# V as the stationary operand in a windowed attention layer, two heads on the two column halves of TensorE

### What does this kernel compute?

```python
# q, k, v: 8 heads of 64; windows of 128 rows; each sees itself and the one before (256 keys)
sim = jnp.einsum('bhwid,bhwjd->bhwij', bq, bk)
sim = jnp.where(mask, -jnp.finfo(sim.dtype).max, sim)
attn = jax.nn.softmax(sim, axis=-1)
out = jnp.einsum('bhwij,bhwjd->bhwid', attn, bv)
...
o = o.transpose(0, 2, 1, 3).reshape(b, n, INNER)   # INNER = 512
x = x + o @ wo
h = shift_token(x)                                  # then layer norm
a, g = jnp.split(h @ w1 + b1, 2, axis=-1)
x = x + (a * jax.nn.gelu(g, approximate=False)) @ w2 + b2
```

### What does the change do?

- `weigh` is one call for all eight heads. V (128 keys by the 64 columns of one head) is the stationary operand and the transposed probabilities (128 keys by 128 rows) are the moving one. The result lies transposed in OB: an even head on partitions 0 to 63, an odd head on 64 to 127. The inner loop alternates between the two.
- `transpose_o` is gone. The inverse row sums are written out over the 64 columns of each head (`rinv` is 128x512, made by one reciprocal of the broadcast `rowsum`, ahead of `rope_products` of k in VectorE's list), transposed on TensorE (`spread_rinv`, into ACC), copied out by ScalarE, and multiplied onto the transposed OB.
- `oT_high` and `oT_low` read the product in the same step instead of OB in the next.
- The order changes: `weigh` stands after `spread_rinv`, ahead of the hidden chunks in even steps and behind two of them in odd steps; `transpose_qk(x, 0)` stands ahead of the last hidden chunk; `pT_out(2)` and `pT_out(3)` stand ahead of `hidden_in`.

```diff
 ...
         rowsum = sb("rowsum", [P, HEADS])
-        rinv = sb("rinv", [P, HEADS])
+        rinv = sb("rinv", [P, INNER])
         pT = sb("pT", [P, OT, 4, P])
 ...
         ysq = o_sb
+        oT_f = o_sb[:].rearrange("p h d -> p (h d)")
         bcT = qT[:].rearrange("p c t -> p (c t)")[0:D_STATE, 0:2 * P]
 ...
                 ins.then_inc(S["hT_psum"], 1)
-
-            def transpose_o(w):
-                pe.wait_ge(S["o_norm"], START + w + 1)
-                for c in range(OT):
-                    ins = nc.tensor.transpose(OB[:, c * P:(c + 1) * P],
-                                              o_sb[:, 2 * c:2 * c + 2, :].rearrange("p h d -> p (h d)"), ident[:])
-                ins.then_inc(S["oT_psum"], 1)
 
 ...
 
-                def weigh(hp):
-                    pe.wait_ge(S["pT_sb"], START + 4 * w + hp + 1)
-                    if hp == 0:
-                        pe.wait_ge(S["v_sb"], START + x)
-                        pe.wait_ge(S["x1_done"], START + w)
-                    for hh, h in enumerate(pair_heads(hp)):
+                def spread_rinv():
+
+                    pe.wait_ge(S["rinv_done"], START + w + 1)
+                    if ffn:
+                        pe.wait_ge(S["x2_done"], START + 4 * (16 * b + i - 1) + j)
+                    for c in range(OT):
+                        ins = nc.tensor.transpose(ACC[:, c * P:(c + 1) * P],
+                                                  rinv[:, c * P:(c + 1) * P], ident[:])
+                    ins.then_inc(S["rinvT_psum"], 1)
+
+                def weigh():
+                    pe.wait_ge(S["pT_sb"], START + 4 * w + OT)
+                    pe.wait_ge(S["v_sb"], START + x)
+                    pe.wait_ge(S["x1_done"], START + w)
+                    for c in range(OT):
                         for s in range(2):
                             slot = (0, QW - 1)[s] if j == 0 else j - 1 + s
-                            ins = nc.tensor.matmul(OB[:, h * HD:(h + 1) * HD], pT[:, hp, 2 * hh + s, :],
-                                                   V[:, slot, h * HD:(h + 1) * HD], start=(s == 0), stop=(s == 1))
-                    if hp == OT - 1:
-                        ins.then_inc(S["attn_psum"], 1)
+                            for r in range(2):
+                                h = 2 * c + r
+                                hp, hh = 2 * (h // 4) + h % 2, (h % 4) // 2
+                                ins = nc.tensor.matmul(OB[r * HD:(r + 1) * HD, c * P:(c + 1) * P], V[:, slot, h * HD:(h + 1) * HD],
+                                                       pT[:, hp, 2 * hh + s, :], start=(s == 0), stop=(s == 1))
+                    ins.then_inc(S["attn_psum"], 1)
 
 ...
                 if ffn:
+                    pe.wait_ge(S["rinvT_sb"], START + w)
                     earlier_downs()
 ...
                 project(x, 0, Q_BANK[:], "q_proj")
-                weigh(0)
                 if ffn and j % 2 == 0:
+                    pe.wait_ge(S["pT_sb"], START + 4 * w + 1)
                     transpose_hidden(f)
-                    probs_T(2)
-                    probs_T(3)
-                    weigh(1)
-                    weigh(2)
+                probs_T(2)
+                probs_T(3)
+                spread_rinv()
+                if j % 2 == 0:
+                    weigh()
+                if ffn:
                     if j == 0:
                         pe.wait_ge(S["rest_ready"], START + 3 * (2 * b + ((i - 1) >> 3)) + 2)
+                    pe.wait_ge(S["pT_sb"], START + 4 * w + 2)
                     hidden_chunk(f, c0)
-                else:
-                    weigh(1)
-                    probs_T(2)
-                    probs_T(3)
-                    if ffn:
-                        hidden_chunk(f, c0)
-                    weigh(2)
-                if ffn:
                     hidden_chunk(f, c0 + 1)
-                weigh(3)
+                if j % 2:
+                    weigh()
                 project(x, 2, S_BANK[3][:], "v_proj")
                 transpose_qk(x, 1)
+                transpose_qk(x, 0)
                 if ffn:
                     hidden_chunk(f, c0 + 2)
-                transpose_qk(x, 0)
                 pe.wait_ge(S["kT_sb"], START + x + 1)
 ...
                     load_xT(b, i + 1, j - 2, y)
-                transpose_o(w)
 
 ...
             def oT_high(w):
-                act.wait_ge(S["oT_psum"], START + w + 1)
-                nc.scalar.activation(oT[0][:].rearrange("p c t -> p (c t)"), OB[:], ACT.Copy).then_inc(S["oT_hi"], 1)
+                act.wait_ge(S["o_norm"], START + w + 1)
+                act.wait_ge(S["wo_out"], START + w)
+                nc.scalar.activation(oT[0][:].rearrange("p c t -> p (c t)"), oT_f, ACT.Copy).then_inc(S["oT_hi"], 1)
 
 ...
 
-                if j or ffn:
-                    oT_high(w - 1)
                 exps(0)
 ...
                 squares_q(x)
+                pT_out(2)
+                pT_out(3)
                 if ffn and j % 2 == 0:
 ...
                     hidden_in(f)
-                pT_out(2)
-                pT_out(3)
+                act.wait_ge(S["rinvT_psum"], START + w + 1)
+                nc.scalar.activation(rinv[:], ACC, ACT.Copy).then_inc(S["rinvT_sb"], 1)
                 if ffn:
 ...
                     gg_high(f, c0 + 1)
+                qT_out(x)
+                if ffn:
                     gelu(f, c0 + 2)
-                qT_out(x)
+                oT_high(w)
                 xT_high(y)
 ...
                 f = 2 * (16 * b + last)
-                oT_high(64 * b + 4 * TRIPS - 1)
                 for h in range(2):
 ...
                 dve.wait_ge(S["oT_hi"], START + w + 1)
-                V_.tensor_tensor(oT[1][:].rearrange("p c t -> p (c t)"), OB[:],
+                V_.tensor_tensor(oT[1][:].rearrange("p c t -> p (c t)"), oT_f,
                                  oT[0][:].rearrange("p c t -> p (c t)").bitcast(F32), ALU.subtract).then_inc(S["oT_lo"], 1)
 ...
                 row_max(0)
-                if j or ffn:
-                    oT_low(w - 1)
                 row_max(1)
 ...
                 sum_squares(x, 1)
+                dve.wait_ge(S["exp_done"], START + 4 * w + 4)
+                V_.reciprocal(rinv[:].rearrange("p (h d) -> p h d", d=HD), rowsum[:].unsqueeze(2).to_broadcast([P, HEADS, HD])).then_inc(S["rinv_done"], 1)
                 rope_products(x, (j + 1) % 2, 1, "mulk")
 ...
                     gate(f, c0)
-                dve.wait_ge(S["exp_done"], START + 4 * w + 4)
-                V_.reciprocal(rinv[:], rowsum[:]).then_inc(S["rinv_done"], 1)
                 if ffn:
 ...
                 dve.wait_ge(S["attn_psum"], START + w + 1)
-                dve.wait_ge(S["rinv_done"], START + w + 1)
-                V_.tensor_tensor(o_sb[:], OB[:].rearrange("p (h d) -> p h d", d=HD),
-                                 rinv[:].unsqueeze(2).to_broadcast([P, HEADS, HD]), ALU.mult).then_inc(S["o_norm"], 1)
+                dve.wait_ge(S["rinvT_sb"], START + w + 1)
+                V_.tensor_tensor(oT_f, OB[:], rinv[:], ALU.mult).then_inc(S["o_norm"], 1)
                 if j == QW - 1:
 ...
                     gate(f, c0 + 2)
+                oT_low(w)
 
 ...
                 f = 2 * (16 * b + last)
-                oT_low(w)
                 xT_low(66 * b + 65)
 ...
                 dve.wait_ge(S["bias_added"], START + f)
```

More of the change, by code:

```diff
@@ L219, in macaron_program @@
             xT_psum xT_hi xT_lo q_proj k_proj v_proj qT_psum kT_psum qT_sb kT_sb scores probsT_psum attn_psum
-            oT_psum oT_hi oT_lo wo_out x1_done sq_done ss_done rope_q rn_clip rn_done k_ready mulq mulk fold_done
+            rinvT_psum rinvT_sb oT_hi oT_lo wo_out x1_done sq_done ss_done rope_q rn_clip rn_done k_ready mulq mulk fold_done
             k_sum max_done negmax exp_done pT_sb v_sb rinv_done o_norm
```

### What did one profiled run look like?

The page is one execution under the profiler, slowest core; times in us unless marked ns, Lnnn a source line. Parts: engine busy times, 40 slices in busy tenths (PEclk is TensorE's granted clock), DMA queues, the critical chain, the costliest instruction groups (busy, mean ns, idle before and its releaser), DMA issues.

```text
span 3773.8 us, 76176 instructions
## 1 busy us (share of the span) xinstructions
PE 3308.5 (88%) x23334; PEld 2914.9 (77%) x23334; DVE 2618.6 (69%) x8232; ACT 2212.0 (59%) x5059; POOL 1937.3 (51%) x1954
## 2 busy tenths in 40 slices
PE   1999999999999999488777776999999999999998
PEld 0788888888888888455545555888888888888887
DVE  4667666766666677388888885766776766667764
ACT  1667777766776777222222224777777776777774
POOL 2455555545555555344444444555555555555554
PEclk9999999999999999788888887999999999999999
DMA  6011101101111101100000003010011010111111
GB/s 209 18 38 31 31 31 31 33 30 31 31 35 37 31 31 34 54 13 29 18 18 19 18 18 119 29 31 31 31 36 34 31 33 28 34 31 33 33 31 39
DMA packets 174657, 138.79 MB, mean 37 GB/s; under 512 B 25179, under 2 KB 171206, under 8 KB 174534
## 3 DMA queue, kind: packets, MB, share of 16 engines
q1 hardware_dynamic: 168144, 136.77, 11.6%
q10 hardware_dynamic: 6390, 0.81, 0.1%
HBM read 83.00 MB, written 46.14 MB: 34 GB/s over the span
## 4 chain that ended last, share of the span: by engine, by line
PE 62%; DVE 14%; issue 11%; ACT 8%; POOL 3%; DMA 1%; SPq 1%; DVEq 0%; POOLq 0%; ACTq 0%
PE SC L462 11%; PE QK L462 10%; PE TP L462 10%; PE OB L601 9%; PE OB L462 3%; PE VB L462 3%; PE SC L581 3%; ACT probs L894 3%; PE SC L589 2%; PE TP L581 2%; PE QK L482 1%; PE TP L589 1%; DVE by_sin L1088 1%; DVE sq_sums L1100 1%; PE VB L758 1%
## 5 line engine op out<-in xcount | busy, mean ns | idle before, releaser
L894 ACT ACTIVATE probs<-probs,neg_maxima,inv_norm 128x256 f32<-128x256 f32 x1024 | 606.5, 594 | 96.6 <-DVE neg_maxima L1177 92.2
L601 PEld LDWEIGHTS OB<-V,pT 128*128 128x128 f32 x4096 | 503.7, 193 | 93.3 <-ACT pT L901 84.5
L601 PE MATMUL OB<-V,pT 128*128 128x64 f32 x4096 | 517.5, 273 | 63.4 <-ACT pT L901 63.4
L1614 POOL TENSOR_TENSOR gg_lo<-gf,gg_hi 128x256 fp32r<-128x256 f32 x384 | 282.7, 736 | 514.7 <-ACT gg_hi L881 514.4
L462 PE MATMUL SC<-hT_hi,w_hi 128*128 128x256 f32 x1024 | 316.6, 309 | 37.5 <-DVE hT_lo L1138 37.2
L1144 DVE SCALAR_TENSOR_TENSOR gf<-SC,small,gl 128x256 f32<-128x256 f32 x256 | 123.3, 482 | 283.4 <-ACT gl L875 283.4
L462 PE MATMUL SC<-hT_lo,w_hi 128*128 128x256 f32 x1024 | 299.1, 292 | 0.0
L462 PE MATMUL SC<-hT_hi,w_lo 128*128 128x256 f32 x1024 | 298.8, 292 | 0.0
L875 ACT ACTIVATE gl<-SC,small 128x256 f32<-128x256 f32 x256 | 121.7, 475 | 266.2 <-PE SC L462 265.4
L1585 POOL TENSOR_TENSOR inv_norm<-sq_sums_clipped,halfpow 128x8 f32<-128x8 f32 x130 | 213.5, 1642 | 72.7 <-DVE sq_sums_clipped L1103 69.2
L1167 DVE CUSTOM_DVE_ANT_0 probs<-SC,mask_rest 128x256 f32<-128x256 f32 x384 | 146.6, 419 | 139.8 <-issue 139.8
(11 more groups left out here) (259 smaller groups left out, 11306.7 us busy)
## 6 DMA issues: line engine op xcount, KB each, us to landing
u_in<-u_dram SPq DMA_DIRECT2D x136, 128.0 KB, 2.1
u_dram<-x SPq DMA_DIRECT2D x64, 256.0 KB, 2.2
u_shift<-u_dram SPq DMA_DIRECT2D x136, 64.0 KB, 2.3
rope_raw<-in_rope SPq DMA_DIRECT2D x136, 64.0 KB, 2.0
xres<-in_x SPq DMA_DIRECT2D x32, 256.0 KB, 2.7
mid<-xres SPq DMA_DIRECT2D x32, 256.0 KB, 2.2
xres<-mid SPq DMA_DIRECT2D x32, 256.0 KB, 2.7
out<-xres SPq DMA_DIRECT2D x32, 256.0 KB, 2.2
```

The source lines that it names most:

```text
L601: ins = nc.tensor.matmul(OB[:, h * HD:(h + 1) * HD], pT[:, hp, 2 * hh + s, :], V[:, slot, h * HD:(h + 1) * HD], start=(s == 0), stop=(s == 1))
L894: ins = nc.scalar.activation(probs[:, hp, hh, :], probs[:, hp, hh, :], ACT.Exp, bias=neg_maxima[:, h:h + 1], scale=inv_norm[:, j % 2, h:h ...
L1614: G.tensor_tensor(gg[1][:, c, :], gf[:, c % 2, :], gg[0][:, c, :].bitcast(F32), ALU.subtract).then_inc(S["gg_ready"], 1)
```

### How long did it take before?

| | |
|---|---|
| median of 3 runs | 3784.38 us |
| the profiled execution, its own time | 3775.68 us |
| its span | 3773.8 us |
| PE busy | 3308.5 us, 88% |
| PE weight loads busy | 2914.9 us, 77% |
| DVE busy | 2618.6 us, 69% |
| ACT busy | 2212.0 us, 59% |
| POOL busy | 1937.3 us, 51% |
| the chain that ended last | PE 62%, DVE 14%, issue 11%, ACT 8%, POOL 3% |

### Did it help?

Change in run time: +5.4%.

The kernel after takes 3991.59 us (median of 4 runs, 3980.55 to 3994.04), the kernel before beside it 3782.80 us (median of 4 runs). The ratio is 1.0545, with a 95% interval of 1.0527 to 1.0563: slower by 209 us, or 1.63 us for each of the 128 steps.

What follows compares the result with a forecast made beforehand. TensorE was taken to bound the transformer steps, near 90% busy. Per step, reciprocal and its wait +3.2 us, V product -2.0 and shorter waits -0.2 made +1.0, times 128 +128 us: 3910 us, range 3670 to 4030.

Steps and rivals of the forecast that it cites:

- The reciprocal's duration: VectorE's reciprocal at 512 elements a row instead of 8: 1.9 us if the excess goes with the elements, taken as 2.5.
- second path: Even steps: rope products and the hidden input's low half come behind the reciprocal on VectorE; TensorE waits; no separate size.
- The V product: TensorE's 32 passes a step: 4.0 us before, some 2 if column halves overlap, else about 4; counted as -2.0.
- The shorter waits: TensorE's waits for transposed probabilities and output get shorter: -0.2 us a step.
- The reciprocal and its wait: VectorE's wide reciprocal, with TensorE's transposes of the inverses waiting for it in every step: +3.2 us a step.

### Why was the prediction right in direction and within its range, and which terms were off?

**The main cause.** The reciprocal made 512 wide is what made the kernel slower. With a reciprocal of 8 columns and a copy to 512 in its place, and all else of the change kept, the kernel took 3573.77 us: 418 us less than the 3991.59 of the change, and 5.4% faster than the kernel before. Put alone into the kernel before, the wide reciprocal took it from 3779.46 to 4109.59 us. So the change holds a gain of about 206 us, which is what the shorter V product saves, and a loss of about 418 us from the reciprocal, and the two together are what was measured.

**The reciprocal's duration.** The prediction read 191 ns at 8 columns beside 172 ns of a plain operation, got 1.9 us for 512 if the excess goes with the elements, and took 2.5 us. It is 3.34 us. The mechanism was right (the excess goes with the elements), the size was not. From 191 ns at 8 to 3343 ns at 512 each element costs 6.25 ns; the copy of 512 columns took 427 ns, under 1 ns an element. By this slope the 8 elements take 50 of the 191 ns, which leaves an estimated 141 ns for the fixed part, less than the 172 ns of the plain operation. So the fixed parts of the two operations differ too, and the 19 ns between them didn't give the slope. The Trainium skill (VectorE: DVE Perf Modes, "First, the fixed hardware budget") has the reciprocal as an iterative divide with a repeat count of 8; the 6.25 ns for every element, against under 1 ns in the copy, agree with that.

**Where it bites.** The prediction said that TensorE's transposes of the inverses wait for it in every step, and they do: 283.0 us, 128 times. They are not the only way, though. With nothing on TensorE waiting for the reciprocal, the wide one cost 330 us all the same, since TensorE then waited for the hidden input (206.0 us against 37.2) behind it on VectorE. The prediction named that second path too, for even steps, but its sum had one term of 3.2 us a step for both.

**The clock.** The sum left it out. After a stop of 2.79 us the granted clock fell from 1.00 to 0.50, that is from 2.4 to 1.2 GHz, during the V product, and stayed there for most of a hidden chunk; after another stop of 1.78 us it stayed at 1.00. From 500 to 1300 us it was 0.92 where it had been 0.98. Filling the wait with useless products, with the wide reciprocal left in place, brought it to 0.99 and the time down by 106 us to 3885.64, with 2560 matmuls more. That is at least a quarter of the 418 us. The Trainium skill (TensorE: Matmul & The Clock Gate, "HAM oscillation — how this bites in real kernels") describes a kernel whose clock drops again and again because TensorE waits for transfers; this trace agrees, with a wait for VectorE in their place.

**The V product.** Predicted: 4.0 us a step becomes 2 if the column halves overlap, which saves 2.0. The 32 passes did become 1.97 us, but the saving was 1.6, and this is the term of the sum that was mis-sized. The 4.0 is four times the 1.00 us from the start of the first of eight passes to the end of the last, and TensorE starts its next product before that end. In the kernel before:

```profile
1064.62 1.00 PE L601 MATMUL OB<-V,pT 128*128 128x64 f32 x8
...
1065.43 0.47 PE L462 MATMUL TP<-wqkv_hi,xT_hi 128*128 128x512 f32 x1
```

The eight passes hold TensorE for 0.81 us here, not 1.00. Counted in this way over all steps, without idle time, the V product takes 3.57 us a step before and 1.95 with the narrow reciprocal. The difference, 1.62 us times 128, is 207 us, and the kernel gained 206.

With all heads on one half the same passes took 3.71 us and the kernel 3724.32 us; with both halves used, but not alternating, 2.02 us and 3582.34 us. So overlap it is, and it doesn't hang on alternating at every pass. The Trainium skill (TensorE: Matmul & The Clock Gate, "Part 3: Packing small matmuls — row/col tiling") says that matmuls on different tiles of the array run concurrently, and these runs agree for two column halves.

**The shorter waits.** The prediction gave them 0.2 us a step. The waits of the V product for transposed probabilities (63.4 us before) and of the output projection for its split input (15.5 us before) are no longer among those of TensorE, 0.6 us a step. Others grew in their place: the wait for the hidden input by 43.7 us (37.2 to 80.9), that for the low half of the next window's input from 7.8 to 30.4 us, and one of 17.7 us for transposed probabilities ahead of the hidden input's transposes is new. With the narrow reciprocal they are as long (79.4, 36.9 and 16.2 us), so they don't come from the wide one. The first goes with the shorter V product that stands ahead of it in even steps: with all heads on one half, and 3.71 us of V product, it is 12.9 us. Summed up the term is nothing: TensorE's idle time is 471.9 us with the narrow reciprocal (span less busy time), and 465.3 before.

**The sum.** Forecast +1.0 us a step, measured +1.63. The forecast 3910 us lay 82 us below the 3991.59, within the range up to 4030. The kernel with the narrow reciprocal splits this. The reciprocal and its wait, forecast at +3.2 us a step (2.5 of it the operation itself, the rest not worked out), cost 418 us, or 3.26 a step. The V product and the waits, forecast at -2.2, gave 206 us, or 1.61 a step. So nearly all of the miss of 0.6 us lies in the second part. That the first fits so well is luck: the operation is 0.84 us longer than was assumed and the clock was left out, but TensorE stands for only 2.2 us a step in front of the inverses, and the 418 us are counted from a narrow reciprocal and copy that take 0.62 us themselves. How the 312 us that the wide reciprocal still costs with its wait filled (3885.64 less 3573.77) split between the path over the inverses and that over the hidden input was not taken apart.

### What carries over to other kernels?

Don't broadcast the input of an operation that costs several nanoseconds an element: take it narrow and copy the result wide, here 0.62 us in place of 3.34. Before an in-order engine that is near its limit is made to wait on a lightly loaded one, add up what stands in that one's list ahead of everything TensorE needs, and count a stop of TensorE for more than its length where the granted clock falls after it. A stationary operand of 64 columns is worth having when the other 64 columns can be given to a neighbouring product: 1.97 us for 32 passes here, and 3.71 without. And take the price of a group of matmuls from its first start to the start of what follows, not to its own end: eight passes were 0.81 us here, not 1.00.

### What did the runs show of the hardware?

- The reciprocal on VectorE took 191 ns at 128x8 and 3343 ns at 128x512, 6.25 ns an element; the copy of 128x512 took 427 ns.
- Two products of 64 columns on different column halves overlap whether they alternate or come four passes at a time: 32 passes in 1.97 and 2.02 us, and in 3.71 us on one half.
- Eight passes of the V product of the kernel before (128 stationary columns, 64 moving) last 1.00 us to the end of the last, and the next product starts 0.81 us after the first of them.
- After stops of 2.79 us (here) and 3.69 us (with the wide reciprocal alone) TensorE's granted clock went to 0.50 for 4 us or more, and after one of 1.78 us it stayed at 1.00; from 500 to 1300 us it stayed at 0.99 on average when the first of these was filled with products, although a stop of 1.83 us in front of a hidden chunk remained.
